# Window attention kernel: x held in a ring of 11 blocks, moved in strips of 14 rows

**Profile.** The page is one execution under the profiler, slowest core; times in us unless marked ns, Lnnn a source line. Parts: engine busy times, 40 slices in busy tenths (PEclk is TensorE's granted clock), DMA queues, the critical chain, the costliest instruction groups (busy, mean ns, idle before and its releaser), DMA issues.

```text
span 1529.9 us, 84594 instructions
## 1 busy us (share of the span) xinstructions
PE 1361.8 (89%) x36832; PEld 1210.0 (79%) x36832; DVE 1047.8 (68%) x2227; ACT 1025.4 (67%) x1912; POOL 977.4 (64%) x1532
## 2 busy tenths in 40 slices
PE   0489899999998999999999989998999989999995
PEld 0377788888887888888888878887888878888884
DVE  5677677677766766777667866777667766666662
ACT  1567677766776677776767766776667666767761
POOL 0546766677665766767667776777667576767433
PEclk9999999999999999999999999999999999999997
DMA  7233344444444444444444443544433333433333
GB/s 211 69 95 88 112 114 129 120 118 124 108 128 100 115 129 104 129 107 132 111 114 134 113 108 108 132 123 116 116 99 97 98 95 89 106 95 93 85 84 105
DMA packets 129892, 170.36 MB, mean 111 GB/s; under 512 B 46898, under 2 KB 101490, under 8 KB 128628
## 3 DMA queue, kind: packets, MB, share of 16 engines
q1 hardware_dynamic: 98292, 100.59, 26.8%
q10 hardware_dynamic: 31232, 64.35, 14.0%
HBM read 132.04 MB, written 31.54 MB: 107 GB/s over the span
## 4 chain that ended last, share of the span: by engine, by line
PE 77%; DVE 8%; issue 6%; ACT 3%; POOL 3%; DMA 2%; SPq 1%; ACTq 0%; POOLq 0%; DVEq 0%
PE ps_a L698 13%; PE ps_b L698 13%; PE ps_q L698 11%; PE ps_k L698 11%; PE ps_a L731 10%; PE ps_s L744 8%; PE ps_s L758 5%; PE ps_k L826 4%; PE ps_q L793 3%; DVE neg_max L632 2%; POOL st_root L336 2%; DVE stat L495 2%; ACT probs L469 1%; DMA bias_in<-in_qkv_b 1%; DVE st_dev L510 1%
## 5 line engine op out<-in xcount | busy, mean ns | idle before, releaser
L632 DVE TENSOR_REDUCE neg_max<-ps_s 77x16 bf16<-77x1232 f32 x256 | 369.6, 1444 | 221.9 <-PE ps_s L758 221.1
L371 POOL TENSOR_TENSOR oT_lo<-o,oT_hi 128x308 f16<-128x308 f32 x256 | 193.7, 756 | 321.1 <-ACT oT_hi L463 321.1
L469 ACT ACTIVATE probs<-ps_s,exp_shift,exp_scale 77x1232 f32<-77x1232 f32 x256 | 349.2, 1364 | 9.9 <-PE ps_s L744 9.1
L731 PE MATMUL ps_a<-probs,v_all 77*32 77x77 f32 x8192 | 200.6, 234 | 41.1 <-issue 39.8
L452 ACT ACTIVATE v_all<-ps_a 77x384 f32<-77x384 f32 x256 | 124.9, 488 | 166.5 <-PE ps_a L698 166.4
L698 PE MATMUL ps_a<-wv_hiA,xT 128*128 128x192 f16 x1024 | 218.7, 253 | 2.5 <-issue 1.8
L345 POOL TENSOR_TENSOR o<-num,inv_all 128x308 f32<-128x308 f32 x256 | 216.2, 845 | 4.7 <-DMA inv_all<-den_dram 4.7
L439 ACT ACTIVATE xT<-ps_k 128x448 f16<-128x448 f16 x347 | 209.5, 642 | 8.9 <-PE ps_k L826 8.9
L731 PEld LDWEIGHTS ps_a<-probs,v_all 77*32 77x32 f32 x8192 | 148.7, 110 | 68.8 <-issue 44.4
L698 PE MATMUL ps_b<-wp_hi,oT_hi 128*112 128x192 f16 x694 | 188.1, 271 | 13.0 <-POOL oT_lo L371 6.8
L433 ACT ACTIVATE num<-ps_a 128x308 f32<-128x308 f32 x256 | 109.3, 427 | 133.0 <-PE ps_a L731 118.6
(11 more groups left out here) (148 smaller groups left out, 3854.9 us busy)
## 6 DMA issues: line engine op xcount, KB each, us to landing
inv_all<-den_dram SPq DMA_DIRECT2D x1024, 38.5 KB
x_stat<-in_x SPq DMA_DIRECT2D x24, 504.0 KB, 6.1
x_norm<-in_x ACTq DMA_DIRECT2D x32, 336.0 KB
x_norm<-in_x ACTq DMA_DIRECT2D x64, 168.0 KB
y_blk<-in_x SPq DMA_DIRECT2D x32, 336.0 KB
y_blk<-in_x SPq DMA_DIRECT2D x64, 168.0 KB
out<-y_blk ACTq DMA_DIRECT2D x32, 336.0 KB
out<-y_blk ACTq DMA_DIRECT2D x64, 168.0 KB
```

The source lines that it names most:

```text
L371: nc.gpsimd.tensor_tensor(oT_tokens(oT_lo, o), by_column(o32[o % 2]), oT_tokens(oT_hi, o), ALU.subtract).then_inc(pool_oT, 1)
L469: nc.scalar.activation(probs[i % 2][:, :, :].rearrange("p g (a n) -> p g a n", a=4), scores(), ACT.Exp, bias=exp_shift[0:TOK, :], scale=ex ...
L632: nc.vector.tensor_reduce(neg_max[:, :, :, HD:HD + 1].rearrange("p a g e -> p g (a e)"), scores(), AXIS.X, ALU.max, negate=True).then_inc( ...
L731: last = mm(o, v_all[s % V_BUFS][:, HEADS * w + NG * j + g, :], probs[s % 2][:, g, at:at + TOK], start=True, stop=True, skip_group_check=True)
```

**Old kernel.**

| | before |
|---|---|
| median of 3 runs | 1517.04 us |
| lowest, highest | 1514.28, 1531.82 us |
| the profiled execution, its time | 1531.71 us |
| its span in the trace | 1529.9 us |
| granted TensorE clock, mean | 0.971 |
| PE busy | 1361.8 us (89%) |
| DVE busy | 1047.8 us (68%) |
| ACT busy | 1025.4 us (67%) |
| POOL busy | 977.4 us (64%) |
| DMA | 170.36 MB, mean 111 GB/s |
| HBM read, written | 132.04 MB, 31.54 MB |
| SyncE's queue q1 | 98292 packets, 26.8% of 16 engines |
| ScalarE's queue q10 | 31232 packets, 14.0% of 16 engines |

**Reference program.**

```python
g = x.reshape(B, H, W, 32, 6)                       # _gn: 32 groups of 6 channels
xn = (g - mean(g, (1, 2, 4))) / sqrt(var(g, (1, 2, 4)) + 1e-5)
xw = windows_of_7_by_11(xn)                         # 77 tokens, 8 x 8 windows an image
qkv = xw @ qkv_w + qkv_b                            # 8 heads of 24
attn = softmax(q @ k.T / sqrt(24))
y = (attn @ v) @ proj_w + proj_b
out = x + y
```

**Patch.** x is loaded once into `x_ring`, 11 blocks deep. Statistics, normalisation and the final sum read it there, the sum is written in place, and the store leaves from it. `x_norm` and `x_split` shrink to three steps of two positions each. A block is loaded as 8 strips, one for each window column (14 partitions, 8448 bytes on each), as is the store, but for the last block's, which stays in pieces over all 112 partitions. Loads move from ScalarE's queue to SyncE's except half of the first image's; the bias rows are loaded ahead of the projection weights and `bp` comes after them. In the prologue ScalarE takes over one of VectorE's copies, and normalisation goes step by step. The second half of an image's statistics runs at three groups per iteration where it ran at two.

```diff
-STAT_PIECES = [(0, 6), (6, 5)]
+RING, STEP_BUFS = 11, 3
+LOAD_LEAD = 8 * RING - 27
...
-V_BUFS, NUM_BUFS, DEN_BUFS, INV_BUFS, ROW_BUFS = 4, 8, 4, 4, 8
+V_BUFS, NUM_BUFS, DEN_BUFS, INV_BUFS, ROW_BUFS = 3, 8, 4, 4, 8
...
-        for h, first in ((0, base - 53), (1, base - 37)):
+        for h in range(2):
             for n in range(GROUPS):
-                at = first + n // 2 if g > 1 else (h * GROUPS + n) // 5 - 3
+                at = base - 47 + n // 2 if h == 0 else base - 31 + n // 3
+                if g == 1:
+                    at = (h * GROUPS + n) // 5 - 3
...
-        x_stat = [sb(f"x_stat{h}", [PART, HALF, CH]) for h in range(2)]
-        x_norm = [sb(f"x_norm{p}", [PART, TILES, CH]) for p in range(2)]
-        x_split = [sb(f"x_split{p}", [PART, TILES, 4 * CA], F16) for p in range(2)]
-        y_blk = [sb(f"y_blk{p}", [PART, TILES, CH]) for p in range(2)]
+        x_ring = sb("x_ring", [PART, RING, TILES, CH])
+        x_norm = [sb(f"x_norm{p}", [PART, 2, CH]) for p in range(STEP_BUFS)]
+        x_split = [sb(f"x_split{p}", [PART, 2, 4 * CA], F16) for p in range(STEP_BUFS)]
...
+        def column(c, w):
+            return x_ring[ROWS * w:ROWS * (w + 1), c % RING, :, :].rearrange("p c d -> p (c d)")
...
@@ sync
-            sp.dma_start(bp[:, :], ...).then_inc(dma_w, 16)
             sp.wait_ge(pool_const, 2)
+            for row in (CB, CB + ROW_G):
+                sp.dma_start(bias_in[row:row + 1, :], b_row).then_inc(dma_rows, 16)
             for g in range(NG):
                 sp.dma_start(p32[ROW_G * g:ROW_G * g + HD, :, :], p_rows[g, :, :, :]).then_inc(dma_rows, 16)
-            for row in (CB, CB + ROW_G):
-                sp.dma_start(bias_in[row:row + 1, :], b_row).then_inc(dma_rows, 16)
-            for h in range(2):
-                sp.wait_ge(stat_read, h + 1)
-                for n in range(2):
-                    sp.dma_start(x_stat[h]..., x_rows[BLOCKS_IMG + 2 * h + n, :, :]).then_inc(dma_stat[h], 16)
+            sp.dma_start(bp[:, :], ...).then_inc(dma_w, 16)
+            for c in range(BLOCKS_IMG):
+                for w in range(NWC // 2, NWC):
+                    load_x(c, w)
+            sp.wait_ge(dma_x[2], landed(2))
+            for c in range(BLOCKS_IMG, 2 * BLOCKS_IMG):
+                for w in range(NWC):
+                    load_x(c, w)
...
-                    sp.dma_start(piece(y_blk[c % 2], k), piece_of(x_blk, c, k)).then_inc(dma_y[c % 2][k], 16)
-                ...
-                        sp.dma_start(x_stat[h]..., x_rows[...]).then_inc(dma_stat[h], 16)
+                c, r = divmod(i + LOAD_LEAD, PAIRS)
+                if r < NWC // 2 and 2 * BLOCKS_IMG <= c < BLOCKS:
+                    reach(sp, dma_out[c % RING][r // 2], NWC // 2 * 16 * (c // RING))
+                    load_x(c, 2 * r)
+                    load_x(c, 2 * r + 1)
@@ gpsimd
+                    if n == PAIRS:
+                        pool.wait_ge(dve_x0, PAIRS)
...
-                    nc.gpsimd.tensor_tensor(x4, x4, of_group(mean_all, g, tiles), ALU.subtract).then_inc(pool_centred, 1)
+                    nc.gpsimd.tensor_tensor(x4, raw, of_group(mean_all, g, tiles), ALU.subtract).then_inc(pool_centred, 1)
@@ scalar
-            for h in range(2):
-                for n in range(2):
-                    nc.scalar.dma_start(x_stat[h]..., x_rows[2 * h + n, :, :]).then_inc(dma_stat[h], 16)
-            for c in range(2):
-                for k in range(len(PIECES)):
-                    load_x(c, k)
+            for c in range(BLOCKS_IMG):
+                for w in range(NWC // 2):
+                    nc.scalar.dma_start(column(c, w), x_blk[c, w, :, :]).then_inc(dma_x[c % RING], 16)
...
-                        act.wait_ge(dve_norm0, (1, 1, 2, 2, 3, 3, 3, 3)[x_s])
+                        act.wait_ge(dve_norm0, x_s + 1)
+                        nc.scalar.activation(x_step(x_split, x_s)[:, :, HI2:LO], x_step(x_norm, x_s)[:, :, CA:CH], ACT.Copy)
...
-                c, r = divmod(i + 18, PAIRS)
-                if r % 2 == 0 and 2 <= c < BLOCKS:
-                    load_x(c, r // 2)
+                c, r = divmod(i - P_LAG - PAIRS, PAIRS)
+                if r < NWC // 2 and 0 <= c < BLOCKS - 1:
+                    act.wait_ge(dve_out, PAIRS * (c + 1))
+                    store_column(c, 2 * r)
+                    store_column(c, 2 * r + 1)
@@ vector
-                last = nc.vector.bn_stats(stat6[g % 2][:, h, n, :], x_stat[h][:, :, GCH * n:GCH * (n + 1)])
+                last = nc.vector.bn_stats(stat6[g % 2][:, h, n, :], x_ring[:, a:b + 1:b - a, :, GCH * n:GCH * (n + 1)])
...
-                    if r % 2 == 0:
-                        dve.wait_ge(dma_y[parity(r)][r % PAIRS // 2], 16 * (r // PAIRS // 2 + 1))
-                    y = x_step(y_blk, r)
+                    y = ring_step(r)
```

More of the change, by code:

```diff
@@ L82, in stat_groups @@
     return out
-M1, DEV, SQ, DEV2, M2, ROOT, NEWTON, RSTD = 21, 20, 19, 18, 17, 16, 15, 14
+M1, DEV, SQ, DEV2, M2, ROOT, NEWTON, RSTD = 20, 19, 18, 18, 17, 16, 15, 14
 def image_at(slot, lead):
@@ L93, in window_attention @@
 def window_attention(nc, x, qkv_w, qkv_b, proj_w, proj_b, out):
-    x_rows = x.rearrange("b (s r) (w c) d -> (b s) (r w) (c d)", r=ROWS, c=WIN_W)
     x_blk = x.rearrange("b (s r) (w c) d -> (b s) w r (c d)", r=ROWS, c=WIN_W)
@@ L109, in window_attention @@
         ones = sb("ones", [128, 128])
-        wA, wB, wB_lo = sb("wA", [CA, 3 * CH]), sb("wB", [128, 3 * CH]), sb("wB_lo", [128, 3 * CH])
+        wA, wB = sb("wA", [CA, 3 * CH]), sb("wB", [128, 3 * CH])
         bias_in = sb("bias_in", [128, 3 * CH])
@@ L172, in window_attention @@
         dma_inv_all = [sem(f"dma_inv_all{p}") for p in range(INV_BUFS)]
[L173 to L176, removed]
+        dma_x = [sem(f"dma_x{p}") for p in range(RING)]
+        dma_out = [[sem(f"dma_out{p}_{k}") for k in range(2)] for p in range(RING)]
+        dma_last = sem("dma_last")
         dma_w, dma_rows, dma_bias = sem("dma_w"), sem("dma_rows"), sem("dma_bias")
@@ L188, in parity, with landed, ring_step @@
             return (s // PAIRS) % 2
[L190 to L199, removed]
+        def column(c, w):
+            return x_ring[ROWS * w:ROWS * (w + 1), c % RING, :, :].rearrange("p c d -> p (c d)")
+        def landed(c):
+            return NWC * 16 * (c // RING + 1)
+        def ring_step(s):
+            t0, n = STEP_TILES[s % PAIRS]
+            return x_ring[:, s // PAIRS % RING, t0:t0 + n, :]
         def x_step(bufs, s):
-            t0, n = STEP_TILES[s % PAIRS]
-            return bufs[parity(s)][:, t0:t0 + n, :]
+            return bufs[s % STEP_BUFS][:, 0:STEP_TILES[s % PAIRS][1], :]
         def xT_tokens(buf, c):
@@ L240, in _ @@
             sp.dma_start(wB[CB:128, :], qkv_w[CA:CH, :]).then_inc(dma_w, 16)
-            sp.dma_start(bp[:, :], proj_b.rearrange("(a c) -> a c", a=1).broadcast_to([128, CH])).then_inc(dma_w, 16)
             sp.wait_ge(pool_const, 2)
+            b_row = qkv_b.rearrange("(a c) -> a c", a=1)
+            for row in (CB, CB + ROW_G):
+                sp.dma_start(bias_in[row:row + 1, :], b_row).then_inc(dma_rows, 16)
             p_rows = proj_w.rearrange("(j g d) c -> g d j c", g=NG, d=HD)
@@ L245, in _, with load_x @@
                 sp.dma_start(p32[ROW_G * g:ROW_G * g + HD, :, :], p_rows[g, :, :, :]).then_inc(dma_rows, 16)
-            b_row = qkv_b.rearrange("(a c) -> a c", a=1)
-            for row in (CB, CB + ROW_G):
-                sp.dma_start(bias_in[row:row + 1, :], b_row).then_inc(dma_rows, 16)
-            for h in range(2):
-                sp.wait_ge(stat_read, h + 1)
-                for n in range(2):
-                    sp.dma_start(x_stat[h][:, n * TILES:(n + 1) * TILES, :].rearrange("p c d -> p (c d)"),
-                                 x_rows[BLOCKS_IMG + 2 * h + n, :, :]).then_inc(dma_stat[h], 16)
+            sp.dma_start(bp[:, :], proj_b.rearrange("(a c) -> a c", a=1).broadcast_to([128, CH])).then_inc(dma_w, 16)
+            def load_x(c, w):
+                sp.dma_start(column(c, w), x_blk[c, w, :, :]).then_inc(dma_x[c % RING], 16)
+            for c in range(BLOCKS_IMG):
[5 more added lines that the diff above has]
+                    load_x(c, w)
             sp.wait_ge(dve_bp, 1)
@@ L278, in _ @@
                             .then_inc(dma_inv_all[b % INV_BUFS], 16)
[L279 to L282, removed]
-                    sp.dma_start(piece(y_blk[c % 2], k), piece_of(x_blk, c, k)).then_inc(dma_y[c % 2][k], 16)
-                for h in range(2):
[L285 to L292, removed]
-                for k in range(len(PIECES)):
-                    sp.wait_ge(dma_out[p][k], 16 * (BLOCKS // 2))
+                c, r = divmod(i + LOAD_LEAD, PAIRS)
[3 more added lines that the diff above has]
+                    load_x(c, 2 * r + 1)
+            for p in range(RING):
+                for k in range(2):
+                    sp.wait_ge(dma_out[p][k], NWC // 2 * 16 * len(range(p, BLOCKS - 1, RING)))
```

(67 more changed lines are left out.)

**Forecast.** The prediction took TensorE, not memory, to bound the loop, with memory on the path in the prologue. From 1517 us it took 10 in the loop and 4 in the prologue, about 1503 us, between 1478 and 1523 us.

**After the run.** Faster: a run takes 4.2% less time than it did.

The kernel after takes 1458.09 us (median of 4, 1451.54 to 1460.74) against 1520.55 us (1514.28 to 1531.82): a ratio of 0.9575, with a 95% interval of 0.9506 to 0.9644. The profiled execution took 1460.74 us, its span 1458.9 us. Ratios leave out runs over 1.5% above the fastest of the same kernel, and since the kernel before scatters by 2.9% (1486 to 1529 us in seven runs of one chip) a ratio can lie off that of the medians.

The account below looks back on a forecast made before the run.

Parts of the forecast that it names:

- The bound: Loop: TensorE bounds it, not memory; PE is busy 280.94 of 300 us from 400 to 700 us.
- the idle time without a releaser ahead of the products with v: Loop: the candidate for shortening, 39.8 us in 27 stalls for which the trace names no releaser.
- fetching of instructions: Loop: possible cause of part of the 39.8 us, instructions fetched past a loaded queue.
- I take a quarter to a third back, some 10 us: Loop: share of the 39.8 us regained if part is instruction fetching; some 10 us as an estimate.
- the one row of 39.8 us: Loop: 27 stalls ahead of the products with v, no releaser named, from which the gain was taken.
- a net gain of 4 us: Prologue: its term in the sum, 4 us less.
- first statistics that start 4 to 8 us sooner: Prologue: start at 25.67 us moves 4 to 8 us earlier, with bias rows first and two blocks no longer competing.
- GpSimd's new wait: Prologue: GpSimd waits for VectorE's last split, which may cost another 1 us.
- that behind the exponential: Loop: TensorE's 13.8 us of waits behind the exponential, expected to stay.
- near 1550 us: Whole kernel: strongest way to a slower time, through strips, about 1550 us; slower by over 2% had chance 0.05.
- the first image land some 10 us after the magnitudes: Prologue, slower case: strips on 14 partitions keep fewer write paths busy, so the image lands some 10 us later.
- Bursts of strips that hold up the denominators: Slower case, about 1550 us in all: bursts of strips on SyncE's queue hold up the denominators.

**Why the prediction was wrong.**

The prediction was 1503 us, between 1478 and 1523; measured were 1458.09 us, ratio 0.9575 (0.9506 to 0.9644).

**The main cause.** TensorE waited for its own instructions, which come by DMA beside the data, 16 KB for every 256 instructions. While x was read three times they came late: 62.0 us of idle time without a releaser, 60.3 of it at the edge of a block of 256 instructions, with 30 stops of over 1.1 us there, and after the longer ones the clock at 1.2 instead of 2.4 GHz. With 60 MB fewer reads 6.9 us of it are left and no such stop. Two idle reads of x added to the kernel after brought 70.0 us and 1536.01 us; one of the three reads taken from the kernel before left 29.5 us and 1475.90 us; strips turned back into pieces over 112 partitions left everything as it was, 6.4 us and 1445.76 us.

**The bound was right.** The prediction said that TensorE bounds the loop, not memory, and that removing reads can only shorten stalls that traffic causes. It named the right ones, the idle time without a releaser ahead of the products with v, and their cause, fetching of instructions, as a guess, which the runs bear out.

**The step that failed: "I take a quarter to a third back, some 10 us".** Measured are 55.1 us (62.0 less 6.9). Two errors are in it. It counted the one row of 39.8 us and not the 22 us of the same kind in smaller rows, since a block's edge falls on any line. And the quarter to a third was an estimate without a reason: of that row 0.3 us are left. The DMA engines' busy share, the measure at hand, wouldn't have given it: it hardly moved from 400 to 700 us, 0.45 to 0.39. With one of the three reads taken from the kernel before it was 0.38 and the idle time 29.5 us; after, 0.39 and 6.9 us. The rates of bytes order these three as the stalls do: 118, 101 and 79 GB/s.

**A term was missing: the clock.** After 3 us of idle the granted clock read 0.51 for 3.4 us. The time at the lower level fell from 90.1 to 36.8 us, worth half of the difference, 26.7 us, as an estimate. The prediction put nothing on it, though the mean clock of 0.971 was at hand.

**The prologue brought no gain.** Forecast was a net gain of 4 us, from first statistics that start 4 to 8 us sooner; up to TensorE's instruction 1024 it took 88.1 us before and 93.5 after, and 88.1 to 90.4 us in four other traces with the same strips. In the kernel before both halves of the first statistics ran without a pause, from 25.6 us. After, they started at 30.94 us: the magnitudes were done at 25.2 us, but VectorE waited for x twice, 7.3 us in all, and the second half began at 39.05 us. The first 20 us moved 132 GB/s where they had moved 244, and a packet of 8448 bytes took 862 ns in the median in the first image's loads on ScalarE's queue, 473 before. The strips have their part in that: with the first image in whole blocks such a packet took 331 ns, and the first and third block landed at 10.4 and 15.4 us instead of 26.3 and 35.6. It gained nothing in sum, as the second image's loads, which wait for the third block alone, then ran beside the second and the fourth, and the second half began at 36.25 us. GpSimd's new wait, priced at 1 us, shows as a wait of TensorE for its first split of 5.2 us where it had been 1.8, but from the end of the statistics to instruction 1024 it took 49.6 us before and 47.9 after.

**The rest.** Stalls 55.1 and clock 26.7 us less, prologue 5.4 and tail 0.6 us more make 75.8 us less; the span fell by 71.0. Some 4 us of the difference are small waits that grew, that behind the exponential from 13.8 to 16.5 us among them, and 1 us is clock of the tail, counted twice. The way in which the prediction saw the time end slower, near 1550 us, came about in one part: it had the first image land some 10 us after the magnitudes, and it did so 14 us after them, at 39.0 us. Bursts of strips that hold up the denominators didn't occur: GpSimd's wait for them fell from 4.7 to 2.6 us.

**Open.** Whether the code waits in the DMA engines or in memory is settled only in part. The same additional bytes copied inside the core, with no read from memory, cost 31.5 us against 85 us, and 31.3 against 70.0 us of idle time without a releaser; so both have a share. At the block edges alone it is 21.5 us against 65.6, and 6.2 without the copies. Some 12 us of the 31.5 lie neither there nor in the clock; 7 of them are idle time behind ScalarE, which its own additional transfers held up.

**What to carry to other kernels.**

In a long unrolled kernel, add up the idle rows of TensorE that have no releaser, over all lines, and look whether the stops lie at one place in every 256 instructions: if so, reads that nothing waits for cost time, and so does the slower clock after the stop. Here the bytes from memory told more of it than the DMA engines' busy share. Reading a block once and keeping it is then worth more than its own waits show.

**What the runs showed of the hardware.**

- Code packets take as long to move in either kernel (median 1031 and 1051 ns), so it is their start that comes late: counted from TensorE's start of instruction 256 k for packet k, 90% start within 7.10 us before and 6.06 after; with two more reads the last percent lies beyond 10.3 us, after beyond 6.7. What holds the start up isn't shown.
- Both kernels have another stop of TensorE, every 9372 instructions, once an image, some 171 us apart in the kernel after: seven of 2.05 to 2.13 us there, and before two of the seven are shorter (0.76 and 0.87 us). The trace of the kernel after names its cause, in GpSimd's, ScalarE's and TensorE's rows:

```profile
332.83 5.43 POOL L333 TENSOR_TENSOR st_root<-st_var,half_power 112x32 f32<-112x32 f32 x1
338.23 0.84 POOL L342 TENSOR_TENSOR o<-num,inv_all 128x308 f32<-128x308 f32 x1
...
339.10 0.47 ACT L457 ACTIVATE oT_hi<-o 128x308 f16<-128x308 f32 x1 [1.94 <-POOL o L342]
339.47 1.35 ACT L463 ACTIVATE probs<-ps_s,exp_shift,exp_scale 77x1232 f32<-77x1232 f32 x1
...
340.97 0.32 PE L752 MATMUL ps_s<-k_hi,q_hi 25*128 25x77 f16 x16 [2.06 <-ACT probs L463]
```

  GpSimd's power for the root of the variance takes 5.43 us, the product `o` behind it starts late, ScalarE waits 1.94 us for it ahead of the exponential, and TensorE 2.06 us for the exponential. Seven of these make 14.5 of the 16.5 us that TensorE waits behind the exponential in the kernel after, and the clock falls for 3.4 us behind five of them. These stops lie at another place in the 256 each time, so they aren't the code's, and no run here tried to move that power elsewhere.
- The Trainium skill (DMA: Bandwidth & Descriptors, Issuing engines are not separate DMA queues) says that transfers started by different engines run on the same 16 DMA engines and interleave. The copies inside the core agree: put on SyncE's and ScalarE's queues, they brought TensorE's idle time at code block edges from 6.2 to 21.5 us.
